# An expert layer on one core: alternating up and down products, with the small steps on other engines

## The diff under test

TensorE now alternates: after each up chunk of the next unit comes an eighth of the down product (three chunks of a tile, 9 matmuls). VectorE adds the bias of a tile as soon as the tile's down product ends, in the middle of its hidden chunks, and makes the weight lows, a quarter at a time. The gate multiply moves from VectorE to ScalarE, between the Gelus. GpSimd keeps the indirect DMAs and the index copies only; it issues the gather of each tile ahead of the scatter of a tile rather than all three in front. The starting values of three semaphores are raised from 1 to 3, and each tile has its own count. The weight lows of the first expert also move to VectorE, ahead of and behind the reading of the routing table.

```diff
-            pool.wait_ge(w1_in, 16)
-            w1_low(0, 0)
-            pool.wait_ge(w2_in, 16)
-            w2_low(0, 0)
...
             def step3(it, u, last):
                 unit = BODY * it + u
-                e = 2 * it + u // UE
-                par = (u // UE + 1) % 2
-                if not last or u + 3 < BODY:
+                more = not last or u + 3 < BODY
+                if more:
                     pool.wait_ge(turned, unit + 1)
                     pool.wait_ge(gate_copied, unit + 1)
-                    gather(it, u + 3)
-                if not last or u < UE:
-                    if u % UE == 0:
-                        w1_low(e + 1, par)
-                    if u % UE == 1:
-                        w2_low(e + 1, par)
+                    unit_tokens(it, u + 3)
                 for j in range(UT):
+                    if more:
+                        gather(it, u + 3, j)
                     n_rows, tile = tile_rows(u, j), UT * unit + j
-                    pool.wait_ge(y_ready, tile + 2)
-
-                    pool.wait_ge(y_added, 16 * (tile + 1))
+                    pool.wait_ge(y_ready, tile + UT + 1)
+
+                    pool.wait_ge(y_added, 16 * (tile + UT))
                     pool.sem_inc(pool_waits, 1)
                     pool.indirect_dma_start(
                         out[:, :], bass.IndirectOffsetOnAxis(ap=unit_token[0:n_rows, u, j:j + 1], axis=0),
...
+            def scale(it, u, j):
+                unit, m = BODY * it + u, tile_rows(u, j)
+                act.wait_ge(y_added, 16 * (UT * unit + j + 1))
+                act.wait_ge(y_summed, UT * (unit + 1) + j + 1)
+                act.sem_inc(act_waits, 1)
+                act.activation(y_out[0:m, j], y_sum[0:m, j], ACT.Copy, scale=gate_of[0:m, u % 3, j:j + 1]).then_inc(y_ready, 1)
...
+                    if c == 4:
+                        scale(it, u, 0)
+                    if c == 5 and (not last or u + 2 < BODY):
+                        input_high(it, u + 2)
+                    if c == 7:
+                        scale(it, u, 1)
+                scale(it, u, 2)
...
+            def w1_low(e, par, b):
+                w1h, w1l, raw = (a[:].rearrange("p k (b h) -> p (k b) h", b=2) for a in (w1_hi[par], w1_lo[par], w1_raw))
+                dve.wait_ge(w1_hi_made, 4 * e + b + 1)
+                dve.tensor_tensor(w1l[:, b], raw[:, b], w1h[:, b].bitcast(F32), ALU.subtract).then_inc(w1_lo_made, 1)
...
+            def add_bias(it, u, j):
+                unit, par, m = BODY * it + u, (u // UE) % 2, tile_rows(u, j)
+                tile = UT * unit + j
+                if u % UE == 0 and j == 0:
+                    dve.wait_ge(b2_in[par], 16 * (it + 1))
+                dve.wait_ge(down_made, tile + 2)
+                dve.wait_ge(y_ready, tile + 1)
+                dve.tensor_tensor(y_sum[0:m, j], ps_y[j][0:m, 0:D], b2_wide[0:m, par], ALU.add).then_inc(y_summed, 1)
...
+            def step3(it, u, last):
+                unit, e, par = BODY * it + u, 2 * it + u // UE, (u // UE + 1) % 2
+                more = not last or u + 1 < BODY
+                if more:
+
+                    dve.wait_ge(down_made, upto(UT * unit + 1))
                 for c in range(HC):
-                    chunk = HC * u + c
-                    if halfway and c == HC // 2:
-                        halfway()
-                    dve.wait_ge(gelu_made, HC * unit + c + 1)
-                    dve.tensor_copy(h_hi[u % 2][:, c, 0:N], h_f32[:, chunk % 3, 0:N]).then_inc(h_hi_made, 1)
-                    if c:
-                        low(c - 1)
-                low(HC - 1)
-
-            input_low(0, 0)
-            hidden_parts(0, 0, halfway=lambda: input_low(0, 1))
-
-            def step3(it, u, last):
-                unit, par = BODY * it + u, (u // UE) % 2
-                if not last or u + 1 < BODY:
-                    hidden_parts(it, u + 1)
-                if not last or u + 2 < BODY:
-                    input_low(it, u + 2)
-                if u % UE == 0:
-                    dve.wait_ge(b2_in[par], 16 * (it + 1))
-                dve.wait_ge(y_added, 16 * (UT * unit + 1))
-                for j in range(UT):
-                    m, tile = tile_rows(u, j), UT * unit + j
-                    dve.wait_ge(down_made, tile + 2)
-                    dve.tensor_tensor(y_sum[0:m, j], ps_y[j][0:m, 0:D], b2_wide[0:m, par], ALU.add).then_inc(y_summed, 1)
-                    dve.wait_ge(y_summed, tile + 2)
-                    dve.tensor_scalar(y_out[0:m, j], y_sum[0:m, j], gate_of[0:m, u % 3, j:j + 1], None, ALU.mult).then_inc(y_ready, 1)
+                    if more:
+                        hidden_high(it, u + 1, c)
+                        if c:
+                            hidden_low(it, u + 1, c - 1)
+                    if c % 2 == 1 and (not last or u < UE):
+                        if u % UE == 0:
+                            w1_low(e + 1, par, c // 2)
+                        if u % UE == 1:
+                            w2_low(e + 1, par, c // 2)
+                    if c == 3:
+                        add_bias(it, u, 0)
+                    if c == 6:
+                        add_bias(it, u, 1)
+                        if not last or u + 2 < BODY:
+                            input_low(it, u + 2)
+                if more:
+                    hidden_low(it, u + 1, HC - 1)
+                add_bias(it, u, 2)
...
+            def down(it, u, part):
                 unit, e, par = BODY * it + u, 2 * it + u // UE, (u // UE) % 2
-                pe.wait_ge(y_summed, UT * unit + 1)
-                if u % UE == 0:
+                if u % UE == 0 and part == 0:
                     pe.wait_ge(w2_hi_made, 4 * e + 4)
                     pe.wait_ge(w2_lo_made, 4 * e + 4)
-                for j in range(UT):
+                for q in range(UT * part, UT * (part + 1)):
+                    j, c = q // HC, q % HC
                     m = tile_rows(u, j)
                     to = ps_y[j][0:m, 0:D]
-                    for c in range(HC):
-                        if j == 0:
-                            pe.wait_ge(h_lo_made, HC * unit + c + 1)
-                        hi, lo = (h[u % 2][:, c, j * P:j * P + m] for h in (h_hi, h_lo))
-                        pe.matmul(to, hi, w2_hi[par][:, c, :], start=(c == 0), stop=False)
-                        pe.matmul(to, hi, w2_lo[par][:, c, :], start=False, stop=False)
-                        ins = pe.matmul(to, lo, w2_hi[par][:, c, :], start=False, stop=(c == HC - 1))
-                    ins.then_inc(down_made, 1)
+                    if c == 0:
+                        pe.wait_ge(y_summed, UT * unit + j + 1)
+                    if j == 0:
+                        pe.wait_ge(h_lo_made, HC * unit + c + 1)
+                    hi, lo = (h[u % 2][:, c, j * P:j * P + m] for h in (h_hi, h_lo))
+                    pe.matmul(to, hi, w2_hi[par][:, c, :], start=(c == 0), stop=False)
+                    pe.matmul(to, hi, w2_lo[par][:, c, :], start=False, stop=False)
+                    ins = pe.matmul(to, lo, w2_hi[par][:, c, :], start=False, stop=(c == HC - 1))
+                    if c == HC - 1:
+                        ins.then_inc(down_made, 1)
             turn(0, 0)
-            up(0, 0, halfway=lambda: turn(0, 1))
+            for c in range(HC):
+                if c == HC // 2:
+                    turn(0, 1)
+                up(0, 0, c)
             def step3(it, u, last):
-                if not last or u + 1 < BODY:
-                    up(it, u + 1)
-                if not last or u + 2 < BODY:
-                    turn(it, u + 2)
-                down(it, u)
+                for c in range(HC):
+                    if not last or u + 1 < BODY:
+                        up(it, u + 1, c)
+                    if c == HC // 2 and (not last or u + 2 < BODY):
+                        turn(it, u + 2)
+                    down(it, u, c)
```

More of the change, by code:

```diff
@@ L385, in step3 @@
                     load_w2(e + 1)
-                    sp.wait_ge(y_summed, UT * UE * e + 1)
+                    sp.wait_ge(y_summed, UT * UE * e + UT)
                     load_b2(e + 1, (u // UE + 1) % 2)
             steps_of_part3(sp, step3)
-            sp.wait_ge(y_added, 16 * (UT * UNITS + 1))
+            sp.wait_ge(y_added, 16 * (UT * UNITS + UT))
         @block.gpsimd
@@ L406, in _ @@
             pool.wait_ge(zeroed, 2)
-            pool.dma_start(out[T:T + P, :], zeros[:, 0:D]).then_inc(y_added, 16)
+            for start, stop in ((0, 48), (48, 96), (96, P)):
+                pool.dma_start(out[T + start:T + stop, :], zeros[start:stop, 0:D]).then_inc(y_added, 16)
             const(pool.affine_select(out=ident[:], in_=ones[:], compare_op=ALU.is_equal, fill=0.0, base=0, pattern=[[-1, P]], channel_multiplier=1))
@@ L458, in _, with unit_tokens, gather @@
             steps_of_part1(pool, step1)
[L460 to L470, removed]
-            pool.wait_ge(w1_in, 16)
-            w1_low(0, 0)
-            pool.wait_ge(w2_in, 16)
```

(141 more changed lines are left out.)

## The program it belongs to

```python
x = x + attention(layernorm(x), ctx)
xf = layernorm(x).reshape(T, D)                 # T = 4096, D = 256
gates = softmax(xf @ Wg.T); topw, topi = top_k(gates, 2)
buf = xf of the tokens of each expert            # (8, 1075, 256)
h = gelu(einsum('ecd,edh->ech', buf, W1) + b1)   # H = 1024
y = einsum('ech,ehd->ecd', h, W2) + b2
out = x + sum over the two choices of topw * y
```

## Baseline

| | before |
|---|---|
| time, median of 3 runs | 643.74 us |
| span of the profiled execution | 644.2 us |
| TensorE matmul busy | 529.2 us (82%) |
| VectorE busy | 403.3 us (63%) |
| ScalarE busy | 202.6 us (31%) |
| GpSimd busy | 330.0 us (51%) |
| granted TensorE clock, 230 to 330, 330 to 430, 430 to 530, 530 to 630 us | 0.91, 0.95, 0.93, 0.98 |
| TensorE busy in the same stretches of 100 us | 86.64, 91.61, 86.36, 87.73 us |
| gate multiply on VectorE (L978), mean of 72 | 1069 ns |
| first of the three up matmuls (L1168), mean of 384 | 348 ns |
| index copy on GpSimd (L482), and the wait behind it, once near 436 us | 0.77 us, 0.87 us |

### Its profile

One profiled execution on the slowest core, in us unless ns is written; L12 is line 12 of the kernel. 1 busy time (PEld: TensorE's weight loads), 2 busy tenths in 40 slices (PEclk: granted clock), 3 DMA queues, 4 the chain that ended last, 5 costly groups with the idle time before them and its releaser, 6 DMA issues. The chain is left out here.

```text
span 644.2 us, 10970 instructions
## 1 busy us (share of the span) xinstructions
PE 529.2 (82%) x3437; PEld 492.0 (76%) x3437; DVE 403.3 (63%) x991; ACT 202.6 (31%) x452; POOL 330.0 (51%) x365
## 2 busy tenths in 40 slices
PE   5976861749999979898899879996998699979970
PEld 3755740429999978898899779985998698979960
DVE  5688799835776575468545764567465856575410
ACT  1245461305343431244123422332332332323200
POOL 6156557025464466346735574546554656555322
PEclk9999785557999989897989898998999799999995
DMA  6245543302223332423242333233323331212221
GB/s 190 96 152 175 166 149 114 109 25 72 72 46 83 54 102 42 91 48 98 43 98 46 98 70 76 51 81 102 52 43 84 104 54 37 46 24 46 27 25 20
DMA packets 40076, 50.10 MB, mean 78 GB/s; under 512 B 4480, under 2 KB 35816, under 8 KB 40048
## 3 DMA queue, kind: packets, MB, share of 16 engines
q0 software_dynamic: 13232, 18.05, 17.2%
q1 hardware_dynamic: 22592, 27.38, 13.2%
q10 hardware_dynamic: 4224, 4.33, 2.0%
HBM read 32.14 MB, written 17.60 MB: 77 GB/s over the span
## 5 line engine op out<-in xcount | busy, mean ns | idle before, releaser
L521 POOL DMA_INDIRECT out_dram<-y_out,unit_token x72 | 116.3, 1615 | 191.6 <-DMA out_dram<-y_out,unit_token 147.4
L622 ACT ACTIVATE h_f<-bank,b1T 128x384 f32<-128x384 f32 (+1 forms) x192 | 107.4, 561 | 305.2 <-PE bank L1172 232.4
L1168 PE MATMUL bank<-in_hi,w_hi 128*128 128x384 f32 (+1 forms) x384 | 133.5, 348 | 42.0 <-ACT h_f L622 41.3
L1188 PE MATMUL bank<-w_hi,h_hi 128*128 128x256 f32 (+1 forms) x576 | 164.7, 286 | 0.5 <-DVE y_sum L976 0.5
L1189 PE MATMUL bank<-w_lo,h_hi 128*128 128x256 f32 (+1 forms) x576 | 162.2, 282 | 0.0
L1190 PE MATMUL bank<-w_hi,h_lo 128*128 128x256 f32 (+1 forms) x576 | 162.0, 281 | 0.0
L1169 PE MATMUL bank<-in_hi,w_lo 128*128 128x384 f32 (+1 forms) x384 | 131.5, 342 | 0.0
L1172 PE MATMUL bank<-in_lo,w_hi 128*128 128x384 f32 (+1 forms) x384 | 131.5, 342 | 0.0
L976 DVE TENSOR_TENSOR y_sum<-bank,b_wide 128x256 f32<-128x256 f32 (+1 forms) x72 | 30.1, 419 | 153.1 <-DMA out_dram<-y_out,unit_token 141.8
L1168 PEld LDWEIGHTS bank<-in_hi,w_hi 128*128 128x128 f32 x384 | 76.4, 199 | 46.0 <-ACT h_f L622 44.7
L1188 PEld LDWEIGHTS bank<-w_hi,h_hi 128*128 128x128 f32 (+1 forms) x576 | 105.6, 183 | 1.2 <-DVE y_sum L976 0.7
(11 more groups left out here) (168 smaller groups left out, 523.8 us busy)
## 6 DMA issues: line engine op xcount, KB each, us to landing
w_raw<-in_L_ffn_W_dram SPq DMA_DIRECT2D x16, 1024.0 KB, 5.4
rows_scratch<-rows ACTq DMA_DIRECT2D x8, 528.0 KB, 3.1
x_sb<-in_x_dram SPq DMA_DIRECT2D x16, 256.0 KB, 2.9
out_dram<-x SPq DMA_DIRECT2D x16, 256.0 KB, 3.0
gathered<-rows_scratch,unit_token POOLq DMA_INDIRECT x72, 2.8
out_dram<-y_out,unit_token POOLq DMA_INDIRECT x72, 3.9
b_wide<-in_L_ffn_b_dram SPq DMA_DIRECT2D x8, 128.0 KB, 3.1
wq_sb<-in_L_xattn_Wq_dram SPq DMA_DIRECT2D x1, 256.0 KB, 3.6
```

The lines of the kernel that those rows point to most:

```text
L521: pool.indirect_dma_start(out[:, :], bass.IndirectOffsetOnAxis(ap=unit_token[0:n_rows, u, j:j + 1], axis=0), y_out[0:n_rows, j, :], None, ...
L622: act.activation(h_f32[:, chunk % 3, 0:N], ps_up[chunk % 3][:, 0:N], ACT.Gelu, bias=cols(b1T, HC * e + c, 1)).then_inc(gelu_made, 1)
L1168: pe.matmul(to, w1_hi[par][:, k, cut], hi, start=(k == 0), stop=False)
L1188: pe.matmul(to, hi, w2_hi[par][:, c, :], start=(c == 0), stop=False)
```

## On the chip

The edit saved 10.1% of the run time.

| | before | after |
|---|---|---|
| time, median (range) | 643.48 us (640.28 to 644.6) | 577.31 us (576.03 to 580.27) |
| span of the profiled execution | 644.2 us | 573.9 us |
| from the first turn of gathered rows to the last down matmul | 144.5 to 623.8: 479.3 us | 140.9 to 557.1: 416.2 us |
| from the last down matmul to the end | 20.4 us | 16.8 us |

The ratio is 0.8991, with a 95% interval from 0.8954 to 0.9028: 66.2 us less between the medians. Between the two profiled executions it is 70.3 us: 63.1 us in the 24 units, 3.6 us ahead of them and 3.6 us behind them.

The account below looks back on a forecast made before the run. TensorE should be the limit in the 24 expert units but stalls behind Gelu: 643.7 - 41.3 (waits) - 6 (slow-clock matmuls) = 596.4 us, rounded to 597 us, range 587 to 610 us.

Parts of the forecast that it names:

- Main cause of the gain: In the 24 expert units: TensorE's twelve stalls behind Gelu, traced to GpSimd's subtractions holding VectorE's multiply; all 41.3 us should go.
- About 0.5 us of slow-clock matmuls after each stall, 6 us together: TensorE in the units: matmuls slowed by the clock behind each of twelve stalls, a further saving of 6 us.
- The time outside the units: Before and after the 24 units: no saving in the sum; only the tail was mentioned, as unchanged.
- The tail of scatters: After the last matmul: the serial scatters, counted as unchanged.
- GpSimd is full: GpSimd before: 103.3 us issuing scatters, 169.5 us idle before them, plus subtractions; bias adds wait 132.9 us for scatters.
- 4.5 us from one scatter to the next: GpSimd after the change: gathers issue while a scatter lands, 1.55 + 2.97 us a tile, some 15.2 us a unit.
- the main danger: Gathers between scatters stretch the cycle to 6.5 us, GpSimd needs about 21 us a unit, near 661 us; slower 0.05.
- Alternating up and down chunks doubles the time that each Gelu has: TensorE's order in the units: claimed to double each Gelu's time, with no separate saving beside the 41.3 us.
- The work that VectorE gives up: VectorE per unit: loses three multiplies of 1.07 us, gains four lows in two units of three, about 3 us.

## Looking back

### Why the prediction had the direction right and the size wrong

The prediction was 597 us with a range from 587 to 610 us; measured were 577.31 us, below that range: 66.2 us less than before where 47 us had been forecast.

**Main cause of the gain: right.** The prediction was that all 41.3 us of TensorE's waits for Gelu would go, and all went. Before, four weight subtractions in a row on GpSimd, thirteen times, held a multiply or a rounding on VectorE for some 5 us. Beside twelve of these holds TensorE waited for Gelu, 41.3 us in all, and behind eight of the twelve it then ran at half clock. With the subtractions alone moved to VectorE, the waits for Gelu were 8.9 us and the 24 units took 433.7 us instead of 479.3 us, in a run of 594.12 us; the shortest run of that kernel took 579.15 us. With the rest of the change and the subtractions left on GpSimd, VectorE was held just as long (4.89 and 5.97 us), and the units took 438.4 us. The whole change takes 416.2 us. The two halves gain 45.6 and 40.9 us apart and 63.1 us together: each removes most of the same stalls, one by removing the hold, the other by giving TensorE other work meanwhile.

**"About 0.5 us of slow-clock matmuls after each stall, 6 us together": this is the step that failed.** Only one slow matmul had been shown, the one right behind a stall (0.69 us where its line's mean is 0.35 us). In the trace, no such stretch follows four of the twelve stalls, but behind the other eight the granted clock was 0.50 for 3.2 to 6.6 us. The matmuls started 0.32 us apart there instead of 0.18 us, and TensorE was busy for 32.43 us of these stretches: some 14 us lost, over twice what had been allowed. The mean clocks of 0.91, 0.95 and 0.93 over three stretches of 100 us stood in the table of the profile before: they fall short of full clock by 21 us, idle time included, and that bound was not worked out. Another 3.4 us in all, the beginnings of the stalls, are hidden in the busy time of the last matmul ahead of each, and 3.7 us of the gain in the units stay unexplained.

**The time outside the units was left out of the sum or counted as unchanged.** In the routing, the subtractions of the first expert held seven small VectorE steps for some 1.2 us each instead of about 0.2 us; the slot table is ready 6.7 us sooner now, and 3.6 us of that reach the first matmul of the units. The tail of scatters, counted as unchanged, is 3.6 us shorter (20.4 to 16.8 us), since the bias adds no longer wait for the whole unit before.

**GpSimd is full: right as an observation, but not the limit.** With the subtractions alone moved, the bias adds still waited 132.5 us for scatters, and TensorE waited only 8.9 us for Gelu. After the whole change GpSimd waits 102.3 us for results. The prediction allowed 4.5 us from one scatter to the next and saw the main danger in 6.5 us, with gathers in between. Such cycles came, 11 of 34 over 6 us, but the median is 5.2 us and TensorE did not wait for one. (The 661 us of that danger doesn't follow from its own rounded figures: 24 units at 21 us instead of 20 us make 24 us more, 668 us.)

**"Alternating up and down chunks doubles the time that each Gelu has": mostly a second safety.** With everything but the alternation, TensorE waited 1.9 us for Gelu, and the kernel took 587.65 us. Of the 66 us the alternation adds the last few: 7.1 us of units between the two traces.

**The work that VectorE gives up was sized by a mean.** The prediction took three multiplies of 1.07 us a unit off VectorE. Where nothing holds one it takes 0.35 us (the median); the mean was the hold itself.

**Why VectorE is held.** The traces show only that it is. The Trainium skill, page "SBUF — State Buffer", section "SBUF: two separate sides", says that VectorE and GpSimd share a pair of SBUF ports. On VectorE's side it is needed by instructions in a two-port mode and, beside a GpSimd instruction that reads SBUF, by those with two inputs there; by the same section of the Trainium skill, whichever starts first has the pair for its whole instruction, and the other is blocked. The trace agrees in that VectorE's multiplies and roundings stand still beside GpSimd's subtractions. It goes further than one instruction: the holds are 4.67 to 6.20 us long beside 4.9 to 5.6 us of four subtractions in a row. No run here shows the ports themselves, or whether these multiplies and roundings run in such a mode.

### What to carry to other kernels

When an instruction takes many times its usual length, look at what another engine runs in exactly that time, and move that one: moving the instruction that is held only passes the hold to the next (with the gate multiply alone moved, 640.18 against 640.56 us). A stall of TensorE costs more than its length if the clock falls behind it: add up the busy time of the stretches at half clock, and price it by the pitch of the same matmuls at either clock (here 0.32 and 0.18 us). Look at the median and the longest beside a mean: 1.07 us were ten multiplies of some 5 us among many of 0.35 us. Two remedies for one stall don't add; time each alone before keeping both.

### What the runs showed of the hardware that was not expected

- A hold can outlast one instruction of the other engine. VectorE's multiply or rounding waited for all four subtractions in a row (5.57 us beside 4.92 us), while in the routing the seven small steps and the subtractions took turns, one step per subtraction (1.18 to 1.30 us each). Why one case takes turns and the other does not stays open. The multiply of 5.57 us is recorded from 440.39 us, 0.49 us ahead of the first subtraction, while GpSimd was still issuing a gather; which of the two held it at first is not shown.
- It seems to go the other way too. With the subtractions alone moved, and VectorE working without gaps, the issue of seven of 72 scatters on GpSimd took 5.01 to 6.11 us, against 1.63 us for the others; with everything but the alternation, two took 4.2 us; after the whole change, none took more than 2.1 us. The Trainium skill, page "SBUF — State Buffer", section "SBUF: two separate sides", says that GpSimd can't write the descriptors of its DMAs while VectorE runs an instruction in a two-port mode; these runs fit that, but none tells it apart from other causes.
- The length of a stall alone does not tell whether the clock falls. Before, a stall of 2.80 us near 296 us was followed by matmuls at a granted clock of 0.50, and one of 3.42 us near 566 us left it at 1.00. With the subtractions left on GpSimd, a stall of 1.73 us near 199 us was followed by a clock of 0.60 over 4.2 us, and one of 1.72 us near 310 us was not.
